# A graph network on one core: base tables spread by pieces, counting moved ahead of the gates, part of a scatter moved to a later stage

## The chip, the core and the metric

One core of a Trainium2 chip runs the whole program in one launch. The metric is the device time of that launch in microseconds (us). Engines by their names in the profile: PE (TensorE), DVE (VectorE), ACT (ScalarE), POOL (GpSimd), SP (SyncE, which here only issues transfers). SPq, ACTq and POOLq are DMA issues of an engine.

## The reference

Four graph layers over 50000 nodes and 50000 edges, 48 features, each layer's output added to its input and normalised:

```python
x = _layernorm(x + _L0_gnn_ref(x, src, dst, L0_gnn_W, L0_gnn_b))         # degree weights, sum over edges, 48x48
x = _layernorm(x + _L1_gnn_ref(x, edge_index, edge_attr_40, edge_weight, # per-edge gate from 40 attributes
                               node_type_119, node_vec, ...))
x = _layernorm(x + _L2_gnn_ref(x, edge_weight1, ..., edge_type_8))       # 8 relations
x = _layernorm(x + _L3_gnn_ref(x, edge_index, ...))                      # 3125 target nodes
```

The parts that matter here:

```python
# L0
ci = rsqrt(max(out_deg, 1)); cj = rsqrt(max(in_deg, 1))
agg = segment_sum(features[src] * ci[src][:, None], dst) * cj[:, None]
h = where(in_deg[:, None] > 0, agg, features)
out = relu(h @ W.T + b)
# L1, per edge
gate = silu(edge_attr @ W1.T + b1) @ W2.T + b2
cw = where(distances < 6, 0.5 * (cos(pi * distances / 6) + 1), 0)
```

## The kernel before

Edges and nodes are padded and laid out on P = 128 partitions: NT = 391 columns of edges (50048 in all), NW = 392 columns of nodes (50176). A *unit* is STEP = 8 edge columns (49 units), a *four* is FOUR = 4 (98 fours). Nodes are handled in NGN = 14 groups of GN = 28 columns. The stages are functions that follow one another, each ended by a barrier: constants, `sort_edges`, `plain_edges("gcn")`, `nodes0`, then the filter, relation and last layers with `nodes1` to `nodes3`, and `finish`. The change touches `sort_edges`, `plain_edges("gcn")` and `nodes0`.

**sort_edges** ranks the edges twice by counting, for r = 0 by `dst` and for r = 1 by `src`, and scatters their words into that order. Per ranking:
- `hots_of` (DVE) makes one-hots of the high and low part of each edge's window, in four parts (QUARTERS, 104, 104, 104 and 79 columns).
- `counts` (PE, 391 small matmuls) and ACT's copies give `cnt`, one column of counts for each edge column.
- `scan` (DVE) totals them (L576), waits for the sums over rows (`sum_up` on PE, L745), runs a prefix scan along 6272 elements (L588), and spreads the result into two bf16 halves `ab` (high half by a cast, L593, the rest by a subtraction, L595), for all 391 columns at once.
- `search` (PE: `turn` L752, `look` L762, `match` L770; ACT copies the turned one-hots) and `ranks` (DVE, eight L609 and L615, L620 per unit) give each edge its place. PE and DVE wait for the whole of `ab` before the first unit. At the end of each quarter L626 to L631 write `row`, and `row_ready` rises.

Between these, in PE's and ACT's order written by hand, stand 50 `gates(k)`: the small network on the edge attributes. SP loads the attributes (`attr_load`), PE multiplies (L724, L730), ACT takes SiLU and copies, SP stores the 48 words of each edge to `gate` in DRAM (L497). Eight gates stand ahead of `counts(0)`, six more ahead of `search(0)`, and in a search one stands after every third unit.

POOL then issues one indirect scatter for each edge column: first 391 of four words each (`pay` to `sorted`, L530), each quarter as soon as its `row_ready` has come, and then 391 of 52 words (`load` to `sorted2`, L542). The last need a slot of `load` (SLOTS = 6 units of 8 columns), which SP fills from `gate` (L511) and ACT with four extra words (`fill`, L892). SP's load and ACT's `fill` of unit k wait until POOL's scatters of unit k - 6 have landed (`placed`). ACT runs `fill` in the same queue as its copies of the *picks*.

**Picks**, per four: DVE makes a lane one-hot `poh` (L676, four instructions) and a window one-hot `woh` (L678, four), PE transposes the first (L809), sums node degrees (L813) and looks up node types (L822), ACT copies the transposes (L898), and DVE picks the types into `extra` (L687). When all 98 fours are done, `ci` = 1/sqrt of the out-degree is made (L914, L702), and the first table is built in 14 groups: ACT's queue loads `x`, DVE multiplies by `ci` (L711), ACT's queue stores 49 words a row, the product and `ci`.

**plain_edges("gcn")**: POOL gathers 391 columns of rows (L1074), PE adds them up by one-hot matmuls as they come (`main_sums`, waiting for `m.arrived`), and DVE adds the sums. ACT does nothing in it.

**nodes0** goes over the 14 groups, each of them through DVE, PE and ACT in a lagged order. SP first loads the four extra words of `sorted2` (`rows2`, L2093), which no one in this stage uses, then the first groups of `x` (L2107). POOL copies `x` (L2122) and multiplies it by a mask of nodes without edges (L2126). DVE makes `h` (L2151, L2154), PE turns and multiplies it (`Product`), DVE adds `x` (L2161) and normalises. In `Product`, a group's last multiply stands behind the first turn of the next group. ACT's queue stores `table1`.

Of the kernel before, what the change touches and what calls it, by code (L numbers as in the profile page):

```python
# [20 lines left out]
P = 128  # L21
N = 50000
D = 48
# [14 lines left out]
NT = -(-N // P)  # L38
NW = 392
# [350 lines left out]
QUARTERS = ragged(NT, 13 * STEP)  # L390
FOUR = 4


def quarter_of(t):

    return t // (13 * STEP)


def sort_edges(nc, c, d):


    with ExitStack() as ctx:
# [30 lines left out]
            "p (i e) -> p i e", i=FOUR) for k in range(2)]  # L433
        pohT = [s.sb(f"pohT{k}", [P, FOUR * P], BF16) for k in range(2)]
# [5 lines left out]
        junk = run_home[:, 12 * NW:12 * NW + STEP * P].rearrange("p (i e) -> p i e", i=STEP)  # L440
        x = [hot_home[:, b * GN * D:(b + 1) * GN * D].rearrange("p (t c) -> p t c", c=D) for b in range(2)]
        rows = [hot_home[:, (2 * D + b * (D + 1)) * GN:(2 * D + (b + 1) * (D + 1)) * GN].rearrange(
            "p (t c) -> p t c", c=D + 1) for b in range(2)]
        assert GN * (4 * D + 2) <= NT * (HI + LO) // 2 and SLOTS * STEP * WS <= LO * (NT + 1)
# [3 lines left out]
        x_loaded, x_stored = s.sems("x_loaded", 2), s.sems("x_stored", 2)  # L448
# [5 lines left out]
        tallied = s.sem("tallied")  # L454
# [4 lines left out]
        dm_ready, rooted, ci_ready, row_built = (s.sem(n) for n in ("dm_ready", "rooted", "ci_ready", "row_built"))  # L459
# [4 lines left out]
        slot_loaded, slot_filled = s.sems("slot_loaded", SLOTS), s.sem("slot_filled")  # L464
# [6 lines left out]
        first, second, every = 8, 6, 3  # L471
        third = first + second + U // every
        fourth = third + 3
# [6 lines left out]
        def _(sp):  # L480
# [13 lines left out]
            for k in range(U):  # L494
                t0, n = units[k]
                sp.wait_ge(gate_copied, k + 1)
                sp.dma_start(d["gate"].rearrange("(p t) c -> p (t c)", p=P)[:, t0 * D:(t0 + n) * D],  # L497
                             gate[k % 2][:, 0:n * D]).then_inc(gate_stored[k % 2], 16)
                if k + 2 < U:
                    attr_load(k + 2)  # L500
            for r in range(2):
# [6 lines left out]
            for k, (t0, n) in enumerate(units):  # L508
                if k >= SLOTS:
                    sp.wait_ge(*landed(placed, k - SLOTS))  # L510
                sp.dma_start(load[k % SLOTS][:, 0:n, 0:D],  # L511
                             d["gate"].rearrange("(p t) c -> p t c", p=P)[:, t0:t0 + n, :]).then_inc(
                    slot_loaded[k % SLOTS], 16)
# [2009 lines left out]
```

## Time and profile before

| | us |
|---|---|
| median of 3 runs | 5062.05 (5057.61 to 5063.8) |
| the profiled execution, its own time | 5068.27 |
| its span in the trace | 5066.6 |
| start to first scatter of `sort_edges` | 218.69 |
| first set of 391 scatters | 559.36 |
| second set of 391 scatters, to the first gather of gcn | 528.20 |
| gcn, to `nodes0` | 560.49 |
| `nodes0` | 261.75 |
| the stages behind it | 2938.1 |

The stages follow one another, so a stage is read by what runs from its first to its last instruction. The last line of the table is the span less the others; nothing in it is changed. The chain of work that ended last, which the profile's page shows, reaches only into the last stage, since each stage ends in a barrier; so the stages are read by windows and timelines of their own.

### The profile page before, as it was taken

How to read it: one execution, taken by the hardware profiler on the slowest of the kernel's cores; microseconds unless marked ns; L12 is line 12 of the kernel's file. 1: busy time of each engine (PE TensorE's matmuls, PEld its weight loads, DVE VectorE, ACT ScalarE, POOL GpSimd, SP SyncE). 2: the span in 40 equal slices, each digit the busy share in tenths (PEclk: the TensorE clock that was granted, in tenths of full speed). 3: DMA queues.
4: the chain of work that ended last, by engine and by line, in shares of the span. 5: the costliest groups of instructions: out<-in, count | busy, mean ns of one | idle time of the engine just before them, and what ended most of it. 6: DMA issues, size and time to landing. Idle time of an engine off the chain costs nothing. (4 is left out here: it accounts for less than half of the span.)

```text
span 5066.6 us, 60291 instructions
## 1 busy us (share of the span) xinstructions
PE 3042.3 (60%) x18147; PEld 2537.6 (50%) x18147; DVE 3326.4 (66%) x8916; ACT 1033.4 (20%) x2347; POOL 2584.6 (51%) x2405
## 2 busy tenths in 40 slices
PE   3786814542366645445555442888888763666667
PEld 2564602221266644445555441666666563666667
DVE  4878725775444437767777996777777687344478
ACT  2332301110000002100002554444444110000003
POOL 0278777777777742377771002777500002777700
PEclk9999956676555555555555555888878655555566
DMA  1111101114211152212221221111100132111123
GB/s 40 36 31 28 38 2 34 40 41 138 68 19 19 19 27 83 75 34 39 40 39 31 51 50 39 20 20 20 16 1 1 35 112 87 19 19 19 19 92 141
DMA packets 287198, 212.91 MB, mean 42 GB/s; under 512 B 211002, under 2 KB 255964, under 8 KB 286892
## 3 DMA queue, kind: packets, MB, share of 16 engines
q1 hardware_dynamic: 143052, 90.50, 7.5%
q0 software_dynamic: 75072, 50.40, 6.4%
q10 hardware_dynamic: 68768, 68.25, 4.1%
q8 instruction: 153, 2.51, 0.2%
q14 instruction: 153, 1.25, 0.1%
HBM read 129.43 MB, written 79.43 MB: 41 GB/s over the span
## 5 line engine op out<-in xcount | busy, mean ns | idle before, releaser
L1074 POOL DMA_INDIRECT last_rows<-tmp_table,keep_take x391 | 427.8, 1094 | 749.9 <-SPq L1180 631.0
L1074 POOL DMA_INDIRECT l_rows<-tmp_table,keep_take x391 | 399.9, 1023 | 565.3 <-POOLq L172 446.4
L530 POOL DMA_INDIRECT tmp_sorted<-sort_pay,sort_row x391 | 440.1, 1126 | 293.4 <-DVE sort_row L631 174.4
L1074 POOL DMA_INDIRECT l_rows<-tmp_table,l_take x391 | 429.8, 1099 | 149.7 <-issue 118.9
L1074 POOL DMA_INDIRECT gcn_rows<-tmp_table,keep_take x391 | 428.1, 1095 | 134.0 <-issue 118.9
L542 POOL DMA_INDIRECT tmp_sorted<-sort_cnt,sort_row x391 | 394.2, 1008 | 119.2 <-issue 119.2
L1095 DVE TENSOR_TENSOR l_acc<-l_acc,psum 128x49 f32 (+2 forms) x1222 | 267.2, 219 | 241.5 <-PE psum L1152 92.9
L687 DVE SCALAR_TENSOR_TENSOR sort_run<-psum,sort_early 128x392 f32<-128x392 f32 x391 | 196.8, 557 | 232.0 <-PE psum L822 232.0
L822 PE MATMUL psum<-sort_zw,sort_pohT 128*128 128x392 bf16 x391 | 125.5, 466 | 316.7 <-ACT sort_pohT L898 316.3
L1152 PE MATMUL psum<-last_rows,last_hot_main 128*128 128x48 f32 x782 | 176.9, 413 | 226.7 <-ACTq L1086 147.6
L1798 PE MATMUL psum<-l_rows,n_hot 128*128 x784 | 173.7, 414 | 203.3 <-DVE n_hot L1809 203.3
L1152 PE MATMUL psum<-gcn_rows,gcn_hot_main 128*128 128x49 f32 x782 | 177.0, 413 | 189.7 <-DVE l_acc L1095 105.7
L1152 PEld LDWEIGHTS psum<-last_rows,last_hot_main 128*128 128x128 f32 x782 | 170.5, 330 | 232.9 <-issue 232.9
L1798 PEld LDWEIGHTS psum<-l_rows,n_hot 128*128 128x128 f32 x784 | 169.3, 331 | 207.7 <-issue 207.7
L1152 PEld LDWEIGHTS psum<-gcn_rows,gcn_hot_main 128*128 128x128 f32 x782 | 170.6, 330 | 196.4 <-issue 196.4
L822 PEld LDWEIGHTS psum<-sort_zw,sort_pohT 128*128 128x128 bf16 x391 | 46.6, 131 | 383.5 <-ACT sort_pohT L898 345.9
L1372 DVE TENSOR_REDUCE rel_best<-psum 128x96 f32<-128x768 f32 x196 | 186.0, 949 | 79.2 <-PE psum L1458 78.7
L609 DVE SCALAR_TENSOR_TENSOR sort_run<-psum,keep_before 128x128 f32<-128x128 f32 x782 | 172.2, 285 | 91.8 <-PE psum L770 91.8
L1152 PE MATMUL psum<-l_rows,rel_hot_main 128*128 128x48 f32 x782 | 166.1, 395 | 104.2 <-issue 99.5
L1530 PE MATMUL psum<-l_rows,n_hot 128*128 x784 | 173.6, 414 | 88.5 <-DVE n_hot L1551 88.5
L1107 DVE TENSOR_TENSOR last_hot_rest<-keep_rest_,keep_lane 128x1024 f32<-128x1024 f32 x49 | 60.0, 1225 | 252.5 <-PE psum L1171 252.5
L1107 DVE TENSOR_TENSOR gcn_hot_rest<-keep_rest_,keep_lane 128x1024 f32<-128x1024 f32 x49 | 60.0, 1225 | 248.2 <-PE psum L1171 248.2
(351 smaller groups left out, 8854.5 us busy)
## 6 DMA issues: line engine op xcount, KB each, us to landing
flt_gate<-tmp_sorted SPq DMA_DIRECT2D x48, 208.0 KB
tmp_table<-n_row ACTq DMA_DIRECT2D x14, 700.0 KB, 3.3
n_x<-tmp_table SPq DMA_DIRECT2D x28, 350.0 KB, 3.3
tmp_table<-sort_hot ACTq DMA_DIRECT2D x14, 686.0 KB, 4.4
sort_hot<-in_x ACTq DMA_DIRECT2D x14, 672.0 KB, 6.7
n_x<-in_x SPq DMA_DIRECT2D x14, 672.0 KB, 4.7
tmp_table<-l_acc ACTq DMA_DIRECT2D x28, 336.0 KB, 5.1
n_x<-tmp_table SPq DMA_DIRECT2D x28, 336.0 KB, 3.0
```

Source lines behind the costliest of these rows:

```text
L530: nc.gpsimd.indirect_dma_start(out=d["sorted"], in_=pay[:, t, :], in_offset=None, out_offset=bass.IndirectOffsetOnAxis(ap=row[0][:, t:t + ...
L542: nc.gpsimd.indirect_dma_start(out=d["sorted2"], in_=load[k % SLOTS][:, i, :], in_offset=None, out_offset=bass.IndirectOffsetOnAxis(ap=row ...
L609: last = v.scalar_tensor_tensor(junk[:, i, :], ps[:, 4 + at % 2, (i - i0) * P:(i - i0 + 1) * P], 1.5, c["before"][:, :], ALU.is_gt, ALU.mu ...
L687: v.scalar_tensor_tensor(junkw[:, i, :], ps[:, 3 + (t0 + i) % 5, 0:NW], 1.0, woh[k % 3][:, i, :], ALU.mult, ALU.mult, accum_out=extra[:, t ...
L822: t.matmul(ps[:, 3 + (t0 + i) % 5, 0:NW], pohT[k % 2][:, i * P:(i + 1) * P], zw[:, :], start=True, stop=True).then_inc(z_looked, 1)
L1074: self.nc.gpsimd.indirect_dma_start(out=self.msgs[:, j * self.S:(j + 1) * self.S], out_offset=None, in_=table, in_offset=bass.IndirectOffs ...
L1095: self.nc.vector.tensor_tensor(to, to, part, ALU.add).then_inc(done, 1)
L1107: self.nc.vector.tensor_tensor(self.hot_rest[u % 2][:, 0:n, :], spread(self.o.rest[:, w0:w0 + n], P), along(self.c["lane"][:, :], n), ALU. ...
L1152: last = self.nc.tensor.matmul(PSUM_OF[self.nc][:, self.banks[u % 2], i * W:(i + 1) * W], self.hot_main[u % 2][:, i, :], self.msgs[:, (j0 ...
L1372: v.tensor_reduce(to[:, i0:i0 + n, :], ps[:, bank:bank + n, 0:NK].rearrange("p b (r j) -> p b j r", r=NR), AX, ALU.max).then_inc(chosen, 1)
L1530: last = nc.tensor.matmul(ps[:, h % 4, i * W:(i + 1) * W], hot[h % 2][:, i, :], msgs[:, bass.ds(at[i], W)], start=True, stop=True)
L1798: last = nc.tensor.matmul(ps[:, h % 4, i * W:(i + 1) * W], hot[h % 2][:, i, :], msgs[:, bass.ds(at[i], W)], start=True, stop=True)
```

## The change

It has seven parts.

1. On PE and ACT, `counts(0)` and `sum_up(0)` stand ahead of all gates; thirteen gates follow, then `search(0)`, in which a gate stands after every fourth unit. Seven gates, `counts(1)`, `sum_up(1)`, six gates and `search(1)` follow. There are 50 gates as before.
2. The four parts are no longer 104, 104, 104, 79 columns but 48, 104, 120, 119 (PIECES). `scan` spreads only the bases of the first piece into `ab`. `ranks` spreads each next piece when it has written the `row` of the one before. PE and DVE wait for a piece, no longer for the whole.
3. `gate` in DRAM has rows of 52 words in place of 48. SP stores the extra words of a unit into them (16-byte elements, `store_extra`), and loads a slot as one contiguous block a partition. ACT's `fill` is gone, and with it ACT's wait for `placed`.
4. The second scatters of the last 14 units (LATE, 111 columns) leave `sort_edges`, which keeps 280. POOL issues the 111 in `nodes0`, from data that SP loads there. Their `row` goes through DRAM (`row2`).
5. Lane one-hots: ACT makes `poh` with four Abs and a Relu a four (L913, L919), where DVE made it with four comparisons.
6. The first table: SP copies `x` to the table from DRAM to DRAM, one 1024-row piece behind each gate store; ACT's queue stores the single column `ci` (50176 elements of 4 bytes) at the end. In gcn, ACT multiplies each gathered row by its `ci` (`weigh_rows`, 8 activations and one copy a unit), and PE waits for that.
7. `nodes0`: DVE does what POOL did. Degrees are done once for all groups. `z` and `mult` are loaded once, behind the late units, and DVE waits for them ahead of its loop. `rows2` is loaded by ACT's queue late in its loop, after the late scatters. `Product` multiplies a group's last part right behind its own turns.

```diff
-QUARTERS = ragged(NT, 13 * STEP)
+PIECES = [(0, 48), (48, 104), (152, 120), (272, NT - 272)]
+LATE = 14
+KEPT = (NU - LATE) * STEP
...
-        first, second, every = 8, 6, 3
+        first, every = 13, 4
...
-                sp.dma_start(d["gate"].rearrange("(p t) c -> p (t c)", p=P)[:, t0 * D:(t0 + n) * D],
-                             gate[k % 2][:, 0:n * D]).then_inc(gate_stored[k % 2], 16)
+                sp.dma_start(d["gate"].rearrange("(p t) c -> p t c", p=P)[:, t0:t0 + n, 0:D],
+                             gate[k % 2][:, 0:n * D].rearrange("p (t c) -> p t c", c=D)).then_inc(gate_stored[k % 2], 16)
                 if k + 2 < U:
                     attr_load(k + 2)
...
+                    sp.dma_start(d["table0"][k * RUN:(k + 1) * RUN, 0:D], d["x"][k * RUN:(k + 1) * RUN, :]).then_inc(
+                        x_copied, 16)
...
-                hold(pool, slot_filled, k + 1, pool_passed)
...
-                st.did(v.tensor_copy(ab[:, :, 0:LO].rearrange("h t l -> h l t"), run[:, :, 0:NT]))
+                spread_bases(r, 0)
+            def spread_bases(r, q):
+                st.did(v.tensor_copy(ab[:, cols, 0:LO].rearrange("h t l -> h l t"), run[:, :, cols]))
+                st.wait()
+                v.tensor_tensor(ab[:, cols, LO:2 * LO].rearrange("h t l -> h l t"), run[:, :, cols],
+                                ab[:, cols, 0:LO].rearrange("h t l -> h l t"), ALU.subtract).then_inc(ab_ready, 1)
...
+                        if q + 1 < len(PIECES):
+                            spread_bases(r, q + 1)
...
-                    v.tensor_scalar(poh[k % 2][:, i, :], c["lane16"][:, :], st_["p"][:, t0 + i:t0 + i + 1], None,
-                                    ALU.is_equal)
...
+            counts(0)
+            sum_up(0)
             for k in range(first):
                 gates(k)
-            counts(0)
-            sum_up(0)
-            for k in range(first, first + second):
-                gates(k)
-            search(0, first + second)
+            search(0, first)
...
+                    last = a(away[k % 2][:, i * P:(i + 1) * P], c["lane16"][:, :], ACT.Abs,
+                             bias=st_["p"][:, t0 + i:t0 + i + 1])
...
+                a(poh[k % 2][:, 0:n, :].rearrange("p i e -> p (i e)"), away[k % 2][:, 0:n * P], ACT.Relu, bias=1.0,
+                  scale=-1.0).then_inc(poh_ready, 1)
...
+                act.dma_start(d["table0"].rearrange("(p w) c -> p w c", p=P)[:, :, D:D + 1],
+                              ci[:, :].unsqueeze(2)).then_inc(ci_stored, 16)
...
+            for i in range(n):
+                last = nc.scalar.activation(x[:, i, 0:D], x[:, i, 0:D], ACT.Copy, scale=x[:, i, D:D + 1])
+            last.then_inc(weighed, 1)
+            act.wait_ge(weighed, u + 1)
+            nc.scalar.activation(x[:, :, D], c["ones"][:, 0:n], ACT.Copy).then_inc(ready, 1)
...
+            dve.wait_ge(tail_loaded, 32)
...
+            for i in range(NGN + 2):
+                if i == 13:
+                    load_words()
```

PE at the start of `sort_edges`, before (L724 and L730 are a gate, L739 the counts, L745 their sum, L752 to L770 a search):

```order
L714 UNCONDITIONAL_BRANCH
L724 MATMUL psum<-sort_early,keep_f 96x512 x2
L730 MATMUL psum<-keep_f,sort_early 128x96 x4
...
L739 MATMUL psum<-sort_hot 25x16 x391
L745 MATMUL psum<-sort_tot,keep_upper 25x16
...
L752 MATMUL psum<-keep_identb,sort_hot 41x128 x16
L762 MATMUL psum<-sort_ab,sort_hotT 128x32 x8
L770 MATMUL psum<-sort_hotT 128x128 x8
```

and now (L763 counts, L769 sum, L748 and L754 a gate, L776 to L794 a search):

```order
L738 UNCONDITIONAL_BRANCH
L763 MATMUL psum<-sort_hot 25x16 x391
L769 MATMUL psum<-sort_tot,keep_upper 25x16
L748 MATMUL psum<-sort_early,keep_f 96x512 x2
L754 MATMUL psum<-keep_f,sort_early 128x96 x4
...
L776 MATMUL psum<-keep_identb,sort_hot 41x128 x16
L786 MATMUL psum<-sort_ab,sort_hotT 128x32 x8
L794 MATMUL psum<-sort_hotT 128x128 x8
```

The counts have gone ahead of the gates, and thirteen gates in a row now stand between their sum and the search, where six stood.

POOL from the scatters to the end of `nodes0`, before:

```order
L530 DMA tmp_sorted<-sort_pay,sort_row 50048x4 x391
L542 DMA tmp_sorted<-sort_cnt,sort_row 50048x52 x391
...
L1074 DMA gcn_rows<-tmp_table,keep_take 128x49 x391
...
L2122 COPY n_kept<-n_x 128x1344
L2126 TENSOR_TENSOR n_own<-n_x,n_alone 128x1344
```

and now:

```order
L559 DMA tmp_sorted<-sort_pay,sort_row 50048x4 x391
L569 DMA tmp_sorted<-sort_cnt,sort_row 50048x52 x280
...
L1097 DMA gcn_rows<-tmp_table,keep_take 128x49 x391
...
L2163 DMA tmp_sorted<-n_late,n_late_row 50048x52 x111
```

111 scatters have moved behind the gathers, into the place of POOL's copies and products.

ACT near the end of `nodes0`, now (L1996 squares, L2002 the root, L2092 copies of turned `h`, L2233 the store of a group of `table1`, L2240 the load of `rows2`):

```order
L1996 ACTIVATE n_norm_square<-n_norm_centred 128x1344
L2233 DMA tmp_table<-n_row 128x1400
L2240 DMA by_src_rows<-tmp_sorted 128x391x4
L2002 ACTIVATE n_norm_root<-n_norm_var 128x28
L2092 ACTIVATE n_xT<-psum 98x512 x3
```

The load of `rows2`, which stood first on SP's queue, now stands between two groups' work on ACT's.

## Rows read from the trace of the kernel before

**Rows 1.** Windows by stage: length, busy of PE, PEld, DVE, ACT, POOL, clock, DMA share, GB/s

```profile
0.00:218.69 218.69, 111.63 (x930) 79.32 (x931) 134.78 (x308) 52.34 (x69) 11.37 (x29) 1.00 0.13 39
218.69:778.05 559.36, 349.20 (x2897) 250.54 (x2897) 360.94 (x1842) 143.12 (x181) 440.11 (x391) 0.89 0.10 25
778.05:1306.25 528.20, 215.88 (x977) 105.04 (x977) 334.00 (x1314) 55.91 (x127) 394.19 (x392) 0.67 0.27 75
1306.25:1866.74 560.49, 352.27 (x1578) 341.05 (x1578) 244.90 (x566) 0.00 (x0) 428.05 (x391) 0.50 0.13 18
```

**Rows 2.** Timeline of POOL: start, duration, instruction, idle time before it

```profile
218.69 1.17 POOL L530 DMA_INDIRECT tmp_sorted<-sort_pay,sort_row  x1 [174.43 <-DVE sort_row L631]
...
374.96 26.36 POOL L530 DMA_INDIRECT tmp_sorted<-sort_pay,sort_row  x1 [0.30 <-issue]
401.62 27.27 POOL L530 DMA_INDIRECT tmp_sorted<-sort_pay,sort_row  x1 [0.30 <-issue]
...
1290.20 0.97 POOL L542 DMA_INDIRECT tmp_sorted<-sort_cnt,sort_row  x1 [0.31 <-issue]
```

**Rows 3.** Timeline of DVE in the first ranking

```profile
74.55 0.35 DVE L655 CAST sort_zw<-sort_z 128x392 bf16<-128x392 int32 x1
108.29 6.66 DVE L576 TENSOR_REDUCE sort_tot<-sort_cnt 25x16 f32<-25x6256 f32 x1 [33.39 <-ACT sort_cnt L854]
...
129.21 13.82 DVE L593 CAST sort_ab<-sort_run 25x6256 bf16<-25x6256 f32 x1
143.06 27.35 DVE L595 TENSOR_TENSOR sort_ab<-sort_run,sort_ab 25x6256 bf16<-25x6256 f32 x1
172.48 0.29 DVE L609 SCALAR_TENSOR_TENSOR sort_run<-psum,keep_before 128x128 f32<-128x128 f32 x1 [2.06 <-PE psum L770]
```

**Rows 4.** Timeline of PE: two gates in a row

```profile
82.66 2.02 PE L724 MATMUL psum<-sort_early,keep_f 80*96 80x512 f32 x2 [3.45 <-DMA sort_early<-in_attr]
...
89.71 2.02 PE L724 MATMUL psum<-sort_early,keep_f 80*96 80x512 f32 x2 [3.37 <-DMA sort_early<-in_attr]
```

**Rows 5.** Groups from 600 to 660, by shape: unheld picks

```profile
L687 DVE SCALAR_TENSOR_TENSOR sort_run<-psum,sort_early 128x392 f32<-128x392 f32 x58 | 29.1, 553 | 0.8 <-PE psum L822 0.8
L678 DVE TENSOR_SCALAR sort_early<-keep_wline,sort_src_w 128x392 bf16<-128x392 f16 x64 | 23.5, 367 | 0.0
L676 DVE TENSOR_SCALAR sort_early<-keep_lane,sort_src_p 128x128 bf16<-128x128 f16 x64 | 15.9, 248 | 1.4 <-DMA tmp_gate<-sort_early 1.4
L898 ACT ACTIVATE sort_pohT<-psum 128x512 bf16<-128x512 bf16 x16 | 9.6, 597 | 49.6 <-PE psum L809 49.6
```

**Rows 6.** Waits from 778 to 1300: total us, times, longest

```profile
ACT sort_cnt L892 <- DMA tmp_sorted<-sort_cnt,sort_row: 424.3, 43, 129.1
```

**Rows 7.** Groups from 1223 to 1300: the end of the sort

```profile
L542 POOL DMA_INDIRECT tmp_sorted<-sort_cnt,sort_row x44 | 54.8, 1246 | 13.4 <-issue 13.4
L711 DVE TENSOR_TENSOR sort_hot<-sort_hot,sort_run 128x1344 f32<-128x1344 f32 x14 | 21.7, 1558 | 37.3 <-DMA sort_hot<-in_x 37.3
```

**Rows 8.** Timeline of SP's queue: six slot loads

```profile
602.24 4.54 SPq L511 DMA_DIRECT2D sort_cnt<-tmp_gate  x6
```

**Rows 9.** DMA issues of `nodes0`: KB each, median us to landing

```profile
n_x<-in_x SPq DMA_DIRECT2D x14, 672.0 KB, 4.7
by_src_rows<-tmp_sorted SPq DMA_DIRECT2D x1, 782.0 KB, 31.5
```

**Rows 10.** Timelines of `nodes0`, SP's queue and DVE

```profile
1867.43 28.99 SPq L2107 DMA_DIRECT2D n_x<-in_x  x2
...
1903.94 2.55 DVE L2154 TENSOR_TENSOR n_h<-n_h,n_own 128x1344 f32<-128x1344 f32 x1 [34.40 <-POOL n_own L2126]
...
2070.30 1.56 DVE L2154 TENSOR_TENSOR n_h<-n_h,n_own 128x1344 f32<-128x1344 f32 x1
...
2085.69 1.56 DVE L2154 TENSOR_TENSOR n_h<-n_h,n_own 128x1344 f32<-128x1344 f32 x1
```

**Rows 11.** Groups of ACT from 2700 to 3100: scaling of 128x48

```profile
L1888 ACT ACTIVATE l_acc<-l_acc,n_inv 128x48 f32<-128x48 f32 x728 | 167.1, 321 | 75.4 <-DVE n_inv L1845 75.4
```

More of the change, by code:

```diff
@@ L547, in _ @@
                 pool.wait_ge(*landed(scattered, k))
+            for k in range(len(soon) - 3, len(soon)):
                 pool.wait_ge(*landed(placed, k))
@@ L703, in _ @@
             dve.wait_ge(ci_ready, 1)
-            for b in range(2):
-                st.did(v.tensor_copy(rows[b][:, :, D], c["ones"][:, 0:GN]))
-            st.wait()
-            for g in range(NGN):
-                b = g % 2
-                dve.wait_ge(x_loaded[b], 16 * (g // 2 + 1))
-                wait(dve, x_stored[b], 16 * (g // 2))
-                v.tensor_tensor(rows[b][:, :, 0:D], x[b][:, :, :], spread(ci[:, g * GN:(g + 1) * GN], D),
-                                ALU.mult).then_inc(row_built, 1)
         @block.tensor
@@ L867, in turns @@
                     gates(at + U // every - 1)
-            for k in range(first):
-                gates(k)
             counts(0)
@@ L2088, in total, with landed @@
             return acc[:, bass.ds((2 * u + b) * (GN * W), GN * W)].rearrange("p (t c) -> p t c", c=W)
+        tiles = [min(STEP, NT - KEPT - u * STEP) for u in range(LATE)]
+        def landed(u):
+            return placed[u % 3], 16 * sum(n for i, n in enumerate(tiles[:u + 1]) if i % 3 == u % 3)
         @block.sync
         def _(sp):
-            with nc.allow_non_contiguous_dma(reason="four words of each row of sorted2"):
-                sp.dma_start(rows2[:, :, :], d["sorted2"].rearrange("(p t) c -> p t c", p=P)[:, :, D:WS]).then_inc(
-                    rows_loaded, 16)
@@ L2115, in _ @@
+            for g in range(2, NGN):
+                own_rows(g)
         @block.gpsimd
         def _(pool):
[L2117 to L2127 removed]
@@ L2128, in _ @@
-            over_nodes(pool, body)
+            hold(pool, row_loaded, 16, pool_passed)
+            for u, n in enumerate(tiles):
+                hold(pool, late_loaded[u], 16, pool_passed)
+                if u >= 3:
+                    hold(pool, *landed(u - 3), pool_passed)
+                for i in range(n):
+                    nc.gpsimd.indirect_dma_start(
+                        out=d["sorted2"], in_=late[:, u, i, :], in_offset=None,
+                        out_offset=bass.IndirectOffsetOnAxis(ap=late_row[:, u * STEP + i:u * STEP + i + 1], axis=0),
+                    ).then_inc(placed[u % 3], 16)
```

315 lines of the change are left out of this document (172 added, 143 removed).

## The prediction

> **What bounds the kernel now.** I read the windows by stage first [rows 1], to see which engine fills each stage, then POOL's timeline [rows 2], for the moments at which it starts, stops or is stretched, then what it waits for: DVE and PE at the start of the sort [rows 3, 4], and the picks [rows 5, 6]. In the first set POOL is busy for 440.11 of 559.36 us [rows 1], and what is left is the 0.3 us between two issues: undisturbed, a scatter takes 0.97 us and the next follows after 0.30 to 0.31, so the pitch is 1.275 us [rows 2]. 391 of them are 498.5 us. The first set took 559.4, so 60.9 us were stretches; two scatters alone, of 26.36 and 27.27 us, hold 51.7 of them [rows 2], and they lie on the long instructions of DVE in the second ranking, whose like in the first are [rows 3]. The second set runs from 778.05 [rows 1] to 1290.20 plus a pitch, 513.4 us, 14.9 over 498.5; at its end 44 scatters take 1246 ns in place of 970, beside L711 [rows 7]. So the sort is: first scatter, 782 pitches, stretches. The picks are not its bound, though they end only at 1223: ACT waited 424.3 us for landed scatters [rows 6]. They are held by POOL, not POOL by them.
>
> **The change part by part.** *First scatter.* Before, DVE waits 33.39 us for the counts, which stand behind eight gates, and totals them at 108.29; it then spreads until 170.4 and the first ranks come at 172.48, the first scatter at 218.69 [rows 2, 3]. Now the total can start when DVE has done its list, at 74.9 [rows 3], and is done at 81.7. The scan of 13.2 us and an eighth of the spread (48/391 of 13.82 + 27.35 = 5.1 us) end near 101, so DVE is early by 70 us. What is late instead is PE: thirteen gates stand ahead of the search. Two gates are 7.05 us apart, 3.37 of it waiting for attributes [rows 4]. The store ahead of that load now has 1024 rows of 192 bytes; six loads of that form took 4.54 us to issue, 0.76 each [rows 8], some 0.5 us more than one block. I take 7.6 us a gate (bounds: 7.05 if nothing is added; 8.7 if the store and the copy of `x`, each 1.2 us of transfers at what the slot loads need, delay the attributes too). So 83 + 12 x 7.6 + 3.9 = 178 for the search. A unit of ranks is 2.47 us and a gate inside adds 3.0 (estimated from the distances in DVE's timeline; 46.2 us from 172.48 to 218.69 for 13 units and 4 gates agree [rows 2, 3]): six units, one gate, the first match and the row are 22. First scatter at 200 (range 190 to 213): -18.7 us.
>
> *Stretches.* The spreads of pieces 1 to 3 in the first ranking, 343/391 of 41.2 = 36.1 us, used to run before POOL began and now run beside its scatters. Long instructions stretched POOL by 51.7 of their 54.4 us, 95%; the 1.56 us products by 12.1 of 21.7 (44 x 0.276), 56% [rows 2, 3, 7]. The pieces last 4 to 8 us each, between the two. I take each to cost its time less 1 us: +30, and the second ranking, cut into eight instructions from two, gives 6 back. Net +24, bounds +12 and +34. The second set then starts at 200 + 498.5 + 60.9 + 24 = 783, 5 us later than before. POOL itself is not starved: 48 scatters take 61 us, the next piece's ranks 52 (11 of spread, 13 units, three gates).
>
> The Trainium skill, "SBUF — State Buffer", section "Who interferes with whom", holds that a tensor_tensor was not seen to stall descriptor generation, an inference of the page, while a cast can. By that rule only the casts, a third of the spreads, would lock, and the sum would be some 16 us lower. The trace speaks against it: a scatter took 27.27 us beside the subtraction L595.
>
> *Second set.* 280 scatters at 1.275 us are 357.0; L711 is gone and its 14.9 us with it. It ends at 783 + 357 = 1140, where before it ended at 1291.5: -151.5 us. That this is POOL's end and not the picks' has to be shown. Per four, DVE now has L678 and L687 alone: 4 x (0.367 + 0.553 + 0.08) = 4.0 us at the durations of [rows 5] less what pitches overlap (before, 58 columns took 60 us with L676 in it, about 3.9 us a four; L676 was 4 x 0.25 busy, so about 3.1 remain). ACT has four Abs of about 0.29 (estimate: half-way between 0.23 for 48 columns [rows 11] and 0.60 for 512 [rows 5]), a Relu of 0.6 and the copy of 0.6: 2.4 us and two semaphore trips. I take 3.1. The second ranking ends later than before: search and ranks of the first from 178 to about 375 (49 units of 2.47, 12 gates of 3, spreads of 36), seven gates, counts, six gates to 488, and 200 us of the same again to about 690. 98 fours of 3.1 are 304, so the picks end near 1007 (with what is begun late), then come `ci` and the column. They have 130 us to spare. Slots: POOL needs 8 columns in 10.2 us, the picks give 8 in 6.2, so POOL waits once, at the most.
>
> *The column.* 50176 elements of 4 bytes, stored by ACT's queue. The nearest row is the load of 50048 elements of 16 bytes, 31.5 us [rows 9]; the slot loads' 192 byte rows are about 18 ns an element and DMA engine [rows 8], which would be 56 us. Started at 1012, with the late extra words (14208 elements) behind it, it lands near 1055 to 1090; the scatters hide it. The Trainium skill, "DMA: Bandwidth & Descriptors", section "Specifications", says that below 512 bytes the engines read, modify and write; twice the time would be 63 us, hidden as well. That is no change of the sum.
>
> *gcn.* ACT was idle [rows 1] and now scales 8 columns a unit, 0.23 to 0.32 us each [rows 11], under 3 us in the 11 that a unit's gathers take. Only the last unit shows: +2.2 us (bounds 1.5 and 4). Had ACT had no room, each unit would pay.
>
> *nodes0.* Before, the rows2 load blocks SP's next issue for 28.99 us and DVE's first L2154 comes at 1903.94, 37 us after the stage's start [rows 10]. Now DVE waits for `z` and `mult`, behind 4.7 MB on the same ring. At 672 KB in 4.7 us less about 2 of latency [rows 9] that is 18 to 20 us, then 3 of work: -16 (bounds -5 and -20). A group takes 15.39 us [rows 10]; DVE gains a product and loses small steps and a wait for PE: -0.3 a group, -4 (bounds 0 and -26, if DVE alone bounds it at 13.4). The load of `rows2` now stands on ACT's queue ahead of two stores; if it blocks the queue for 29 us as it did SP's, ACT reaches its next store 14 us later, and I take +8 (bounds 0 and +18). 111 late scatters take 142 us plus DVE's stretches, 160 of the 200 that are there ahead of that load. Sum -12.
>
> Total: -151.5 + 2.2 - 12 = -161 us, on the profiled execution 5068.3 to 4907; the median of the runs is 6.2 lower, so 4900. Of the 111 scatters moved, 141.5 us, nearly all is the gain; the rest of the change about balances itself.
>
> **The rivals.** (a) *Gates and locks dearer:* 8.7 us a gate (+13), locks of +34 (+10), nodes0 without gain (+12): 4920 to 4937. For it: two more transfers a gate beside a load that PE waits for. Against: the DMA engines are busy for 0.13 of the time there [rows 1]. Chance 0.2. (b) *Locks and loop cheaper:* short spreads lock half (-12), nodes0 DVE-bound (-22): 4864 to 4880. Chance 0.17; the skill's rule on tensor_tensor would land here too, and the trace bears it out in nothing. (c) *The picks bound the end.* From 783 + 357 = 1140 back to 691 less 40 of `ci` and column there are 409 us, 4.2 us a four; above this POOL waits. PE's clock is 1.0 of full at 600 to 660 but 0.67 over the second set [rows 1], and L809, L813 and L822 would take up to twice their time at the lower level, 1.2 GHz. 4.8 us a four gives +60: 4920 to 4965. Chance 0.08. (d) *Slower:* the column's 4-byte elements. POOL's gather in gcn cannot start before they have landed. From 1012 there are 128 us of cover, and a gain of 161 to eat: the kernel is slower from 290 us on, 92 ns an element on each of 16 DMA engines, against the 10 and 18 of the rows above. At 100 ns it is 5085. For it: no write of such a form is in the trace. Chance 0.04. (e) The change does not do what it says, the 111 scatters run into the end of nodes0 and POOL's loads there slow DVE's products: most of the gain is back, 5050 to 5062, chance 0.01.
>
> **How the numbers follow.** The likeliest case, 4900 with its own range of 4882 to 4918, has 0.5. (a) 0.2, (b) 0.17, (c) 0.08, (d) 0.04, (e) 0.01. The range runs from 4864 to 4938, through (a) and (b); it leaves out (d), (e), most of (c) and the ends of the others, between 0.1 and 0.2 in all. A measurement of this kernel can tell about 0.2%, 10 us. Faster by more: 0.95, within: 0.01, slower: 0.04.
>
> **What would show it.** The first scatter at about 200; the first set of 391 until 783, with six stretched scatters of 4 to 8 us before 345; 280 scatters at 1.275 us to 1140 with no idle time of POOL for a slot; ACT's last Relu near 1007; the first gather 15 us behind the last scatter, as now [rows 1, 2]; gcn longer by 2; the first product of nodes0 about 20 us after its start, and 111 scatters done before ACT's load of `rows2`. It would be wrong if POOL shows waits for `slot_loaded` or rows, if the column's landing stands ahead of the first gather, or if a gate takes over 9 us.

## The result and the profile after

The changed kernel takes 4924.71 us (median of 4 runs, 4921.77 to 4929.33) against 5062.32 before: 137.6 us less, ratio 0.9731 with a 95% interval of 0.9714 to 0.9747. The forecast was 4900, the range 4864 to 4938. The profiled execution took 4923.75 us, its span is 4922.0.

Windows of the changed kernel by stage, with the columns of [rows 1]: from the start to the first scatter, the first set, the second set to the first gather, gcn, `nodes0`.

```profile
0.00:209.95 209.95, 77.39 (x681) 54.16 (x681) 81.38 (x174) 40.36 (x53) 11.36 (x29) 1.00 0.24 45
209.95:791.47 581.52, 389.80 (x3177) 279.52 (x3177) 407.99 (x1942) 195.75 (x302) 462.29 (x391) 1.00 0.24 39
791.47:1161.29 369.82, 150.36 (x945) 77.35 (x945) 239.47 (x955) 185.41 (x463) 270.39 (x281) 0.82 0.61 42
1161.29:1737.26 575.97, 351.77 (x1578) 340.96 (x1578) 245.07 (x566) 104.03 (x440) 441.53 (x391) 0.50 0.13 18
1737.26:1986.29 249.03, 129.44 (x588) 120.39 (x588) 184.68 (x188) 51.10 (x85) 135.48 (x111) 0.51 0.51 109
```

Against [rows 1] and the table ahead of the change:

| stage | before | forecast | after |
|---|---|---|---|
| to the first scatter | 218.7 | 200 | 209.95 |
| first set | 559.4 | 583 | 581.5 |
| second set, to the first gather | 528.2 | 372 | 369.8 |
| gcn | 560.5 | 562.7 | 576.0 |
| `nodes0` | 261.75 | 250 | 249.0 |
| what follows | 2938.1 | 2938 | 2935.7 |

Two stages are over their forecast: the first by 10 us, gcn by 13. The other four are under theirs by 7 us together, so the profiled span is 16 us over its forecast. The rest of the miss in the medians (24.7 us) is mostly the 6.2 us that the forecast took off, since the profile of before lay that much over its median, while the profile of the changed kernel lies 1 us under its own.

POOL's timeline, which answers to [rows 2]. The first two scatters, two pairs in the first ranking's remainder, the end of the second set:

```profile
209.95 3.30 POOL L559 DMA_INDIRECT tmp_sorted<-sort_pay,sort_row  x1 [165.67 <-DVE sort_row L664]
213.56 6.93 POOL L559 DMA_INDIRECT tmp_sorted<-sort_pay,sort_row  x1 [0.30 <-issue]
...
265.08 4.19 POOL L559 DMA_INDIRECT tmp_sorted<-sort_pay,sort_row  x1 [0.30 <-issue]
269.57 8.20 POOL L559 DMA_INDIRECT tmp_sorted<-sort_pay,sort_row  x1 [0.31 <-issue]
...
329.83 4.65 POOL L559 DMA_INDIRECT tmp_sorted<-sort_pay,sort_row  x1 [0.30 <-issue]
334.78 8.35 POOL L559 DMA_INDIRECT tmp_sorted<-sort_pay,sort_row  x1 [0.30 <-issue]
...
1145.98 0.95 POOL L569 DMA_INDIRECT tmp_sorted<-sort_cnt,sort_row  x1 [0.31 <-issue]
1161.29 1.12 POOL L1097 DMA_INDIRECT gcn_rows<-tmp_table,keep_take  x1 [14.35 <-DVE keep_take L1003]
```

The six long scatters stand beside DVE's casts and subtractions. DVE's timeline at the first pair:

```profile
208.84 0.21 DVE L664 SCALAR_TENSOR_TENSOR sort_row<-sort_dst_over,sort_dst_f 128x48 int32<-128x48 int32 x1
208.97 3.76 DVE L626 CAST sort_ab<-sort_run 25x1664 bf16<-25x1664 f32 x1
212.76 7.37 DVE L628 TENSOR_TENSOR sort_ab<-sort_run,sort_ab 25x1664 bf16<-25x1664 f32 x1
```

PE's timeline, two gates in a row, the like of [rows 4]: they are 9.07 us apart (8.96 in the mean of ten), not 7.05, and the wait for the attributes is 5.4 us, not 3.4.

```profile
93.86 2.02 PE L748 MATMUL psum<-sort_early,keep_f 80*96 80x512 f32 x2 [5.57 <-DMA sort_early<-in_attr]
95.67 1.86 PE L754 MATMUL psum<-keep_f,sort_early 97*128 97x96 f32 x8
102.93 2.02 PE L748 MATMUL psum<-sort_early,keep_f 80*96 80x512 f32 x2 [5.40 <-DMA sort_early<-in_attr]
```

ACT's queue at the end of the sort, and DMA issues from 1000 to 1160 (KB each, median us to landing):

```profile
1030.27 0.61 ACTq L937 DMA_DIRECT2D tmp_table<-sort_run  x1
1030.98 85.77 ACTq L942 DMA_DIRECT2D tmp_gate<-sort_extra  x1
```

```profile
tmp_gate<-sort_extra ACTq DMA_DIRECT2D x1, 222.0 KB, 112.6
tmp_table<-sort_run ACTq DMA_DIRECT2D x1, 196.0 KB, 91.6
```

The column takes 91.6 us and the late words land at 1030.98 + 112.6 = 1143.6, 2.4 us before POOL's last scatter is issued. The forecast had counted on 1090 at the latest. That is the second limit of this sort, and it is close: the run without scaling, below, puts what was left of the cover at about 9 us.

### The profile page after: what moved, and what is told of

Read it like the earlier page. It is cut to its first block and busy times, and to the rows that moved or that the text cites. A ratio compares the mean times of both kernels' runs of the same rounds, so it can differ in the third digit from the quotient of the medians.

```text
span 4922.0 us, 60416 instructions
## 1 busy us (share of the span) xinstructions
PE 2997.3 (61%) x18147; PEld 2522.3 (51%) x18147; DVE 3231.9 (66%) x8484; ACT 1304.5 (27%) x3215; POOL 2578.3 (52%) x2377
## 5 line engine op out<-in xcount | busy, mean ns | idle before, releaser
L559 POOL DMA_INDIRECT tmp_sorted<-sort_pay,sort_row x391 | 462.3, 1182 | 284.6 <-DVE sort_row L664 165.7
L1097 POOL DMA_INDIRECT gcn_rows<-tmp_table,keep_take x391 | 441.5, 1129 | 133.2 <-issue 118.9
L569 POOL DMA_INDIRECT tmp_sorted<-sort_cnt,sort_row x280 | 270.4, 966 | 85.4 <-issue 84.2
L642 DVE SCALAR_TENSOR_TENSOR sort_cnt<-psum,keep_before 128x128 f32<-128x128 f32 x782 | 172.2, 285 | 202.6 <-PE psum L794 202.6
L1834 PEld LDWEIGHTS psum<-l_rows,n_hot 128*128 128x128 f32 x784 | 169.3, 331 | 207.8 <-issue 207.8
L1216 ACT ACTIVATE gcn_rows<-gcn_rows 128x48 f32<-128x48 f32 x391 | 93.5, 321 | 592.2 <-DMA gcn_rows<-tmp_table,keep_take 592.2
L1566 PEld LDWEIGHTS psum<-l_rows,n_hot 128*128 128x128 f32 x784 | 169.3, 331 | 92.7 <-issue 92.7
L1175 PEld LDWEIGHTS psum<-l_rows,rel_hot_main 128*128 128x128 f32 x782 | 154.2, 302 | 121.0 <-issue 121.0
```

The costliest lines, as they stand in the source:

```text
L559: nc.gpsimd.indirect_dma_start(out=d["sorted"], in_=pay[:, t, :], in_offset=None, out_offset=bass.IndirectOffsetOnAxis(ap=row[0][:, t:t + ...
L569: nc.gpsimd.indirect_dma_start(out=d["sorted2"], in_=load[k % SLOTS][:, i, :], in_offset=None, out_offset=bass.IndirectOffsetOnAxis(ap=row ...
L642: last = v.scalar_tensor_tensor(junk[:, i, :], ps[:, 4 + at % 2, (i - i0) * P:(i - i0 + 1) * P], 1.5, c["before"][:, :], ALU.is_gt, ALU.mu ...
L1097: self.nc.gpsimd.indirect_dma_start(out=self.msgs[:, j * self.S:(j + 1) * self.S], out_offset=None, in_=table, in_offset=bass.IndirectOffs ...
L1175: last = self.nc.tensor.matmul(PSUM_OF[self.nc][:, self.banks[u % 2], i * W:(i + 1) * W], self.hot_main[u % 2][:, i, :], self.msgs[:, (j0 ...
L1216: last = nc.scalar.activation(x[:, i, 0:D], x[:, i, 0:D], ACT.Copy, scale=x[:, i, D:D + 1])
```

## The experiments

All times are medians; each run had the kernel before beside it (5058.5 to 5060.1 us). Stage times are from each run's own profile.

**Two late units in place of fourteen.**

```diff
-LATE = 14
+LATE = 2
```

> The changed kernel with 2 late units in place of 14, so that 376 of the 391 second scatters stand in the sort and 15 in nodes0. Theory: POOL's issue pitch sets the end of the second set, so its 96 more scatters cost 96 x 1.275 = 122.4 us there, and nodes0 gives back some 8 to 15 us (12 fewer loads ahead of z and mult, 15 scatters beside its products in place of 111): about 5035 us. Rival: the late scatters cost nodes0 a good part of what the sort gains; then nodes0 is shorter by 30 us or more and the whole is near 5015. Rival: the landing of the column and the late words set the end of the sort and not POOL; then the second set is longer by less than 120 us, since it has slack to use up first.

Measured: 5025.59 us (ratio 0.9934, 0.9917 to 0.9950). Windows of its second set, gcn and `nodes0`:

```profile
789.00:1279.77 490.77, 148.01 (x932) 76.06 (x929) 236.22 (x941) 182.64 (x456) 362.19 (x376) 0.74 0.46 42
1279.77:1846.16 566.39, 353.13 (x1578) 341.22 (x1578) 245.35 (x566) 104.04 (x440) 431.94 (x391) 0.50 0.12 18
1846.16:2086.59 240.43, 127.66 (x588) 118.68 (x588) 184.71 (x188) 51.09 (x85) 16.61 (x15) 0.51 0.46 91
```

96 more scatters cost 121.0 us in the sort, 1.26 each: POOL's pitch is the price, and the first rival (a good part paid back in `nodes0`) falls. The total is 9 us under the 5035 expected, since gcn, in which nothing was edited, took 566.4 us and not 576.0; by the medians the 96 moved scatters are worth 101 of the 138 us. `nodes0` is 8.6 us shorter, 7.0 of it ahead of its first group (12.0 us from the stage's start to the first L2197, against 18.95). From the first to the last group it took 193.4 us, against 195.1 with 111 scatters beside it. Scatters put beside own-row work are nearly free; what they cost stands ahead of the first group, where SP loads their rows (twelve loads fewer here).

**All bases of the first ranking before its first rank.**

```diff
-                spread_bases(r, 0)
+                for q in range(1 if r else len(PIECES)):
+                    spread_bases(r, q)
...
-                        if q + 1 < len(PIECES):
+                        if r and q + 1 < len(PIECES):
```

> The changed kernel with all four pieces of the first ranking's bases spread before its first rank; the second ranking is left in pieces. Theory: the search waits for thirteen gates, so DVE has the time, the first scatter stays at 210 us, and the six scatters of 3.3 to 8.4 us before 345 are gone: first set 582 - 30 = 552 us, total 4895 to 4900. Rival by the rule that a tensor_tensor does not stall the issues: only the casts' part goes, -10 us. Rival: the column and late words, which land at 1143.6 us, hold the end of the sort; then the second set is longer by what the first loses, and the total falls by only 3 us plus what the picks are earlier.

Measured: 4885.38 us (0.9654, 0.9638 to 0.9670), 39 us less than the changed kernel, of which 31 are the edit's, as follows; another 5.5 are gcn's (570.5 us), in which nothing was edited. Its first scatter and the change of sets:

```profile
208.04 1.14 POOL L559 DMA_INDIRECT tmp_sorted<-sort_pay,sort_row  x1 [163.76 <-DVE sort_row L665]
...
758.42 0.95 POOL L569 DMA_INDIRECT tmp_sorted<-sort_cnt,sort_row  x1 [0.30 <-issue]
```

The first scatter comes no later, though DVE spreads 36 us more ahead of it: it waited for the gates. The first set falls from 581.5 to 550.4, by 31.1 us; all the stretches before 345 are gone. So the rival by the rule on tensor_tensor (10 us) falls. The column starts at 980, not 1030, since the rankings end earlier, so the sort's second limit moved with the first and nothing was lost (the wait ahead of the first gather is 14.3 us, as before), and the rival of the column falls too. The spread by pieces, in the first ranking, was a loss of 31 us that the rest of the change covered.

**The copies of `x` issued among the picks' slot loads.**

```diff
                 if k + 2 < U:
                     attr_load(k + 2)
...
-                    sp.dma_start(d["table0"][k * RUN:(k + 1) * RUN, 0:D], d["x"][k * RUN:(k + 1) * RUN, :]).then_inc(
-                        x_copied, 16)
...
                 store_extra(k)
                 load_slot(k - 1)
+                copy_x(2)
```

> The changed kernel with the 49 copies of x into the first table taken from behind the gate stores and issued among the slot loads of the picks, two a unit. Theory: the copies delay the attribute loads, a gate falls from 9.07 us back to about 7.5, the first scatter comes at 191 in place of 210, total about 4907. Rival: the 192-byte rows of the gate store do it; the gates stay at 9 us and the total within 3 us of 4925. Further: the copies now run beside the picks' slot loads; if these are held up by over 100 us, POOL waits for slots and the second set grows.

Measured: 4908.49 us (0.9700, 0.9684 to 0.9716). The gates are 8.28 us apart (ten of them, from 92.94 to 175.75 on PE's timeline), and the first scatter comes at 202.2, 7.7 us earlier. So the copies cost 0.7 us a gate of the 1.9 extra, and 1.2 are something else: the theory and the first rival were each right in part. Of the 16 us in the total, the first scatter gives 7.7; gcn, at 570.7, gives another 5.3, and in it nothing was changed.

**The last two edits together.**

> The two edits before together. If POOL alone bounds the sort they add up, -30 and -18: about 4877. If the column and the late words are next, their landing (1143.6 us in the changed kernel, earlier now by what the rankings are) shows as idle time between the last scatter and the first gather above its 14.4 us, and the sum falls short of 48 us by that.

Measured: 4882.11 us (0.9643, 0.9627 to 0.9659), 3 us under the bases alone, not 16. The wait ahead of the first gather is 14.43 us, so the second limit is not in it. The first scatter is 5.6 us earlier than in the kernel with the bases alone; the first set is 1.8 longer, the second 1.0, gcn 2.3, `nodes0` 2.3 shorter. So the copies are worth 6 to 8 us at the first scatter in both pairs of kernels, and the difference between 16 and 3 is mostly that of gcn (570.7 against 576.0 in one pair, 572.8 against 570.5 in the other).

**No scaling in gcn.**

```diff
-                plain_edges(nc, c, d, order, "gcn", "table0", D + 1, acc, order_edges=True, weigh=True)
+                plain_edges(nc, c, d, order, "gcn", "table0", D + 1, acc, order_edges=True, weigh=False)
```

> The changed kernel without ACT's scaling of gathered rows in gcn: PE waits for the gathers alone, as before, and the source weights ci are left out of the sums, so its output differs. gcn took 576.0 us with the scaling and 560.5 before. Theory: the scaling delays PE and so DVE's adds by 2 to 3 us in every unit, and there they meet other gathers of POOL and stretch them; without it gcn is back at 560 to 562 us and the first to the last gather at 546. Rival: the place of the table in memory (rows written from DRAM, one column apart) makes gathers slower; then gcn stays at 566 to 576 without the scaling.

Measured: 4920.59 us (0.9725, 0.9705 to 0.9744; this kernel leaves `ci` out of its sums). gcn's window:

```profile
1173.35:1734.10 560.75, 352.21 (x1578) 340.99 (x1578) 244.86 (x566) 0.00 (x0) 428.32 (x391) 0.50 0.13 18
```

560.75 us, as before the change (560.49), with the table written the new way: the rival on the table falls, and the scaling costs the 15 us of this pair. POOL's gathers took 441.5 us with it and 428.3 without, 13.2 of the 15.2. The groups of gathers in the changed kernel and in this one:

```profile
L1097 POOL DMA_INDIRECT gcn_rows<-tmp_table,keep_take x391 | 441.5, 1129 | 133.2 <-issue 118.9 <-DVE keep_take L1003 14.4
```

```profile
L1097 POOL DMA_INDIRECT gcn_rows<-tmp_table,keep_take x391 | 428.3, 1095 | 143.4 <-issue 118.9 <-DVE keep_take L1003 24.6
```

In the changed kernel DVE's nine adds meet a gather that they stretch to 1.89 us in about every second unit, and one of 1.30 in the others:

```profile
1566.65 1.89 POOL L1097 DMA_INDIRECT gcn_rows<-tmp_table,keep_take  x1 [0.30 <-issue]
1567.64 3.23 DVE L1118 TENSOR_TENSOR l_acc<-l_acc,psum 128x49 f32 x9
...
1578.11 1.30 POOL L1097 DMA_INDIRECT gcn_rows<-tmp_table,keep_take  x1 [0.31 <-issue]
1578.52 3.23 DVE L1118 TENSOR_TENSOR l_acc<-l_acc,psum 128x49 f32 x9
```

Before, the same place shows 1.25 us in both of two neighbouring units. That the scaling causes it is shown; that it works through the moment of the adds is what the rows suggest, no run shifted the adds alone.

The total hardly fell, for another reason. In this run, and in the next, which both leave the sort as it is in the changed kernel, the first gather waited 24.6 and 24.8 us for what usually takes 14.4: the column took 106.0 and 107.7 us and the late words 130. Here they landed at 1164.4, 20.8 us later than in the changed kernel, and the first gather came 12.1 us later: the first 9 us of the delay cost nothing (7 in the next run), and that was the cover the changed kernel had left. The second limit of the sort costs 10 us where the column is that slow.

**`rows2` loaded by SP's queue.**

```diff
             for g in range(2, NGN):
                 own_rows(g)
+            for u in range(LATE - 3, LATE):
+                sp.wait_ge(*landed(u))
...
+                sp.dma_start(rows2[:, :, :], d["sorted2"].rearrange("(p t) c -> p t c", p=P)[:, :, D:WS]).then_inc(
+                    rows_loaded, 16)
...
-                if i == 13:
-                    load_words()
```

> The changed kernel with the load of rows2 in nodes0 issued by SP's queue behind its last load of x, and not by ACT's queue between two stores. Theory: ACT's store of group 11, held for 15.7 us, and with it DVE's wait of 7.7 us for a root, go; nodes0 falls from 249.0 to about 241 us unless the load, some 31 us from about 1938, now ends last (1970 to 1975, which gives 243). Rival: the stage's end is set by its last DVE work in any case and the load delays the stores through the DMA engines; then nothing changes.

Measured: 4924.78 us (0.9735, 0.9718 to 0.9751), `nodes0` at 241.8 in place of 249.0. The 7.2 us forecast by the theory are in the stage. The total did not fall: the slow column, told above, took 10 us in the same profile, and the first scatter came 2.4 us later, while gcn, unedited, was 7 us shorter. In the changed kernel ACT's queue shows what goes, a store held for 15.68 us, and ACT's next root stands 14.14 us behind it:

```profile
1945.30 0.59 ACTq L2240 DMA_DIRECT2D by_src_rows<-tmp_sorted  x1
...
1960.08 15.68 ACTq L2233 DMA_DIRECT2D tmp_table<-n_row  x1
...
1975.81 0.23 ACT L2002 ACTIVATE n_norm_root<-n_norm_var 128x28 f32<-128x28 f32 x1 [14.14 <-issue]
```

**Eight gates ahead of the first search**, with the bases spread first.

```diff
-        first, every = 13, 4
+        first, every = 8, 4
...
-        fourth = third + 13
+        fourth = third + 18
```

> The kernel with all bases of the first ranking spread first (4885.4 us), and eight gates ahead of the first search in place of thirteen, the other five behind it. If POOL alone bounds the sort, the first scatter comes 45 us earlier, at 163, and the total is 4840. If the late words, which land 111 us behind the start of the column store (981 us), are next, the first gather comes at 1107 in place of 1128, idle time of some 20 to 25 us stands ahead of it above the usual 14, and the total is about 4864.

Measured: 4873.58 us (0.9629, 0.9613 to 0.9645). POOL's last scatter and first gather:

```profile
1073.74 0.96 POOL L569 DMA_INDIRECT tmp_sorted<-sort_cnt,sort_row  x1 [0.30 <-issue]
1116.41 1.12 POOL L1098 DMA_INDIRECT gcn_rows<-tmp_table,keep_take  x1 [41.70 <-DVE keep_take L1004]
```

The first scatter comes at 166.9, 41 us earlier, and POOL's last 39 us earlier. But the late words land at 992.2 + 116.9 = 1109.1, and POOL waits 41.7 us, 27 above the usual (20 to 25 expected). The second limit is now the one that bounds, and it takes back most of the gain.

**The same with the late words stored during the picks, unit by unit, and `rows2` by SP.**

```diff
+                if k >= 3 and k % 2 == 1:
+                    late_words((k - 3) // 2)
...
-            act.wait_ge(z_picked, NT)
...
-                act.dma_start(d["gate"].rearrange("(p t) c -> p t c", p=P)[:, KEPT:NT, D:WS],
-                              extra[:, KEPT:NT, :]).then_inc(late_stored, 16)
```

> The kernel of the run before, with the late units' extra words stored unit by unit from ACT's queue during the picks, ahead of the column, and with rows2 loaded by SP's queue in nodes0. The column alone then lands 75 to 92 us behind its start near 981, at about 1065, and POOL's last scatter is at about 1068: first gather near 1085, nodes0 some 8 us shorter, total about 4835. Rival: the column takes its 92 us whatever stands behind it and starts later by the fourteen issues on ACT's queue (0.6 us each): first gather at 1095, total 4847.

Measured: 4845.09 us (0.9572, 0.9556 to 0.9588). The column starts at 990.6, takes 95.7 us, and the first gather is at 1096.9, 24.0 us of wait: the rival was right, within two microseconds. The column takes as long with no late words behind it. `nodes0` takes 242.7.

**Lane one-hots by DVE again**, in the changed kernel.

```diff
+                    v.tensor_scalar(poh[k % 2][:, i, :], c["lane16"][:, :], st_["p"][:, t0 + i:t0 + i + 1], None,
+                                    ALU.is_equal)
...
-                    last = a(away[k % 2][:, i * P:(i + 1) * P], c["lane16"][:, :], ACT.Abs,
-                             bias=st_["p"][:, t0 + i:t0 + i + 1])
-                a(poh[k % 2][:, 0:n, :].rearrange("p i e -> p (i e)"), away[k % 2][:, 0:n * P], ACT.Relu, bias=1.0,
-                  scale=-1.0).then_inc(poh_ready, 1)
```

> The changed kernel with the lane one-hots made by DVE again, four comparisons a four, and no Abs and Relu on ACT. If the picks are hidden behind POOL, as the prediction had it with 130 us to spare, nothing changes. If the column and the late words behind them are the end of the sort already, as their landing within 4 us of POOL's last scatter says, then every microsecond of the picks counts: 3.84 us a four, the pace before, against 2.97 now, over 98 fours is 85 us; the column starts near 1115 and the sort ends 70 to 85 us later, total 4995 to 5010.

Measured: 4942.13 us (0.9765, 0.9749 to 0.9781), 17 us more. The end of its sort:

```profile
1102.23 0.61 ACTq L919 DMA_DIRECT2D tmp_table<-sort_run  x1
...
1143.71 0.96 POOL L569 DMA_INDIRECT tmp_sorted<-sort_cnt,sort_row  x1 [0.30 <-issue]
1199.43 1.12 POOL L1079 DMA_INDIRECT gcn_rows<-tmp_table,keep_take  x1 [54.76 <-DVE keep_take L985]
```

The column starts 72 us later and the first gather comes 38 us later (the total shows less of it, since gcn took 569.7 us and the stages behind `nodes0` 2926.0, 6 and 10 less than in the changed kernel, with nothing edited there). So the picks were not hidden; but neither did every microsecond count, and the 4995 to 5010 expected was 53 us too high. The column took 73.4 us here in place of 91.6, a good part of it with no scatters beside it. From 850 to 950 DVE is busy without a gap in both kernels; with four of its instructions a four on ACT the picks take 2.95 us a four, and 3.76 without.

**Gates stored as contiguous blocks again**, on the kernel with the copies moved.

```diff
-                sp.dma_start(d["gate"].rearrange("(p t) c -> p t c", p=P)[:, t0:t0 + n, 0:D],
-                             gate[k % 2][:, 0:n * D].rearrange("p (t c) -> p t c", c=D)).then_inc(gate_stored[k % 2], 16)
+                sp.dma_start(d["gate48"].rearrange("(p t) c -> p (t c)", p=P)[:, t0 * D:(t0 + n) * D],
+                             gate[k % 2][:, 0:n * D]).then_inc(gate_stored[k % 2], 16)
...
```

> The kernel with the copies of x moved to the picks (4908.5 us, 8.25 us a gate), and the gates stored as contiguous blocks of 48 words again, into a table of their own, with the extra words in another and two loads for each slot. Theory: what is left of the longer gate is the store's 1024 rows of 192 bytes; a gate falls to 7.05 to 7.2 us and the first scatter comes at 188 in place of 202. Rival: it is the gates' place (DVE's scan and spread run beside them now): the gate stays at 8.2 us. The slot loads, two for each unit, may cost the picks time, so the total is not part of this expectation.

Measured: gates 7.07 us apart (ten, 91.54 to 162.28), first scatter at 188.7, total 4909.08 (0.9704, 0.9685 to 0.9723). So the store's rows of 192 bytes are the other 1.2 us, and the rival (the gates' place) falls. The 13.5 us won at the first scatter were lost behind the sort: `nodes0`, which now brings each late unit with two loads, took 262.5 us in place of 247.0, and gcn, unedited, 576.4 in place of 570.7. The second set, whose slots take two loads too, stayed at 369.6.

**The fastest kernel, with the copies moved.**

> The fastest kernel so far (4845.1 us) with the copies of x moved to the picks as well. Its sort ends with the column's landing, 14 us behind POOL. Without the copies each gate ahead of the picks is 0.8 us shorter, the column starts 14 us earlier (as it did between 4885.4 and 4882.1 us kernels) near 977 and lands near 1073, with POOL's last scatter near 1068: total 4833. Rival: the copies keep the DMA engines while the column is stored, it lands 10 to 20 us later than its start allows, total 4840 to 4850.

Measured: 4830.27 us (0.9549, 0.9532 to 0.9566), 94 us under the changed kernel. Its end of the sort:

```profile
1067.32 0.95 POOL L579 DMA_INDIRECT tmp_sorted<-sort_cnt,sort_row  x1 [0.30 <-issue]
1082.65 1.11 POOL L1117 DMA_INDIRECT gcn_rows<-tmp_table,keep_take  x1 [14.38 <-DVE keep_take L1023]
```

The column started at 970.6 and took 81.2 us, so it landed 15 us before POOL's last scatter, and POOL bounds the sort again. The rival (copies beside the column make it land later) falls. Moving the copies is worth 14 us in the sort here, where the column had decided its end; where POOL did, it moved the first gather by 9 and by 3 us.

## Why the prediction was right, and where it was not

The range held the time, the sign and the main mechanism held; the likeliest value was 25 us low. That nothing worse came of the sort's second limit was in part luck, as told below. By the prediction's steps:

*First scatter.* Forecast 200, measured 209.95. The gate was taken at 7.6 us, with an upper bound of 8.7 "if the store and the copy of `x`, each 1.2 us of transfers at what the slot loads need, delay the attributes too". It was 9.0. The two delays are now measured apart: 1.2 us by the rows of 192 bytes, 0.7 by the copy, and the wait for attributes grew with them (3.4 us with neither, 4.4 to 5.0 with the rows, 4.9 to 5.6 with both). The bound of 8.7 is 1.65 over 7.05, less than the two transfers of 1.2 us that it names; both in full would have given 9.45 and held the measured gate. The second gate came only 2.9 us behind the first, its attributes being there already, which gave back 4.7 of the 15 us that the eleven others cost over 7.6 each. The rest of the step (a search that starts 4 us behind the last gate, 22 us to the first scatter) held: the last gate began at 183.5, and 183.5 + 3.9 + 22 is 209.4.

*Stretches.* Forecast +24, measured 581.5 - 559.4 = +22.2. The six scatters exceed 0.97 us by 29.8 in sum, against 30 forecast. The rule of the Trainium skill that was weighed ("SBUF — State Buffer", "Who interferes with whom": a tensor_tensor was not seen to stall descriptor generation) does not hold here: the scatters of 6.93, 8.20 and 8.35 us lie beside subtractions. What the prediction did not do is price the alternative: DVE had 70 us to spare ahead of the first rank, it says so itself, and could have spread all bases there. Spreading them by pieces in the first ranking bought nothing and cost 31 us.

*Second set.* Forecast 372 to the first gather, measured 369.8. 280 pitches, no idle time for slots, L711's stretches gone; and two late units in place of fourteen give 1.26 us for each of the 96 scatters back. This term, 141.5 + 14.9, is more than the whole gain of 137.6 us, where the forecast had it at nearly all; the other parts of the change together cost time.

*The picks and the column.* Here the prediction was right by luck. The second ranking ended at 732 where "about 690" was forecast; the thirteen gates between the rankings, 9.3 us apart and not 7.6, are about half of that. The picks ran at 2.95 us a four (3.1 forecast), and the column started at 1030 (1012). But its landing was put at 1090 at the latest, from 18 ns an element and DMA engine for rows of 192 bytes. That figure does not come out of [rows 8], where six loads of 1024 rows issue in 4.54 us, 12 ns an element. Measured are 91.6 us for 50176 elements, 29 ns on each of 16 engines, and 22 us more for the late words. Of the 128 us of cover between 1012 and 1140 about 9 were left. In two other runs of the same sort they were less than nothing, and 10 us were lost. Rival (c) put the danger in the picks' pace and (d) in the element's price; it was the sum of both that mattered, and each alone was priced too far from it. The clock on which (c) rested did not fall: from 733 to 1022.9 the granted clock was 1.00, the level of 2.4 GHz, with PE busy for 186 of 290 us. (Its "1.0 of full at 600 to 660" was misread too: [rows 1] do not have that window, and in it the clock was 0.94.) By the Trainium skill, "DMA: Bandwidth & Descriptors", section "Specifications", the prediction named an estimate of 63 us beside its sum; that was nearer, and still short of the 91.6 measured.

*gcn.* Forecast +2.2, measured +15.5. The step that failed: "Only the last unit shows." Without the scaling gcn is back at 560.75. ACT had the room, as forecast, but POOL's gathers took 13 us more; the prediction had put that term at nothing. In eleven kernels with the scaling gcn took 566 to 576 us with no edit in it, so the scaling costs 6 to 16 us; why the size varies is open.

*nodes0.* Forecast -12, measured -12.7. The start gained 18 us (16 forecast): 18.95 us to the first L2197, where 37.2 stood [rows 10]. The period gained nothing in the middle: groups are 15.6 us apart (1826.84 to 1842.47), as before (1977.00 to 1992.56); the forecast had -0.3 for each. The load of `rows2` cost 7.2 (8 forecast), by the run with SP's queue.

## What to carry to other kernels

Where a queue of indirect transfers bounds a stage, count what holds each issue, and move long DVE instructions to a time at which that queue is idle, even if they become ready much earlier than needed; pieces are worth it only where the first piece is waited for. Before work is taken off the bound, write down when each other chain of the stage lands: with 141 us taken from POOL, the stage ended about 9 us short of where a store that nobody had waited for would have held it. A store of single words is priced by its elements, and such stores, rows of odd width and copies belong where no latency-bound loop shares their queue.

## What the runs showed of the hardware

- A store of 50176 single words took 91.6 us beside POOL's scatters, 29 ns an element on each of 16 DMA engines (81.2 to 107.7 in other runs, and 73.4 where scatters ran beside it only for its first 42 us). The load of 50048 elements of 16 bytes took 31.5 [rows 9].
- 222 KB of late words in 14208 elements of 16 bytes landed 22 us behind the column; the same 222 KB stored as one block a partition, in the run with contiguous blocks, landed 1.5 us behind it.
- A store in 1024 rows of 192 bytes in place of blocks made a gate, which waits for the attribute load behind it, 1.2 us longer (7.07 to 8.28), a copy of 1024 such rows from DRAM to DRAM 0.7 us (8.28 to 8.96).
- Cut into pieces of 4 to 8 us, DVE's casts and subtractions stretched POOL's scatters by 29.8 of the 36.7 us that they last themselves: 3.30 and 6.93 us beside 3.76 and 7.37.
- 111 scatters in place of 15 beside own-row work of other engines lengthened it by 1.7 us of 193.4.
